# Self-attention's weights and values kept in float32, each head on 32 columns of TensorE, with one PSUM bank reserved for turning queries and keys

## The diff under test

The exponentials are no longer split: v4 and probs are float32, and v4 has 32 columns for each head, 16 of values and 16 of ones. Each head of a quad writes 32 partitions of one of two banks, whose other half takes the turning back, once for four heads instead of once for two. The low parts of weights and values and the sum of two parts go. The bank this frees is psT, in which keys and queries are turned, one after the other; the scoring for maxima keeps its two banks. The maxima are split by ScalarE and GpSimd instead of VectorE; steps of the turn are moved; the last turning of batch 0 and a layer norm move from self-attention's start into cross-attention's end.

```diff
-        self.psT = self.psS = psQK
+        self.own_bank = psT is not None
+        self.psT = [psT, psT] if self.own_bank else psS
+        self.psQK = [psT, psS[0]] if self.own_bank else psS
...
+    def high_maxima(self, act, b, half):
+        self.wait_maxima(act, b, half)
+        self.nc.scalar.activation(self.maxima_columns(half, 0), self.maxima_of(half), ACT.Copy).then_inc(self.mhi_done, 1)
+    def low_maxima(self, pool, b, half):
+        pool.wait_ge(self.mhi_done, 2 * b + half + 1)
+        self.nc.gpsimd.tensor_tensor(self.maxima_columns(half, self.PAIRS), self.maxima_of(half),
+                                     self.maxima_columns(half, 0).bitcast(F32), ALU.subtract).then_inc(self.mlo_done, 1)
...
+    def turn_qk(self, pe, b, u, half):
...
+            if not self.own_bank:
+                wait(pe, self.max_done, self.ROUNDS * b + 4 * u)
+            elif u > 0:
+                pe.wait_ge(self.qT_done, self.QUADS * b + u)
+        elif self.own_bank:
+            pe.wait_ge(self.kT_done, self.QUADS * b + u + 1)
...
-                 (4, 1): ("maxima",), (5, 0): ("turn2",), (6, 0): ("round8",), (6, 1): ("round10",)}
+                 (4, 1): ("maxima",), (5, 0): ("turn2",), (6, 0): ("round8",), (6, 1): ("round10",), (7, 1): ("turn3",)}
...
-    PHI_LAG, PV_LAG, COPY_LAG, BACK_LAG, NORM_LAG = 1, 3, 5, 6, 9
-    TURN_X, QK, TURN_O, PROJECT_O = 2, (4, 5), 8, 9
-    TURN_QK = (7, 10, 13, 16)
-    MAXIMA = (8, 11, 14, 17)
-    VALUES, SPLIT_VALUES = 11, (17, 19)
+    COLS = 2 * DH
+    PV_LAG, COPY_LAG, BACK_LAG, NORM_LAG = 3, 7, 8, 9
+    TURN_X, QK, TURN_O, PROJECT_O = 1, (3, 4), 8, 9
+    TURN_QK, COPY_QUERIES = (6, 8, 11, 14), (7, 9, 12, 15)
+    FIRST_PAIR, FIRST_MAXIMUM, SECOND_PAIR = (7, 10, 13, 16), (8, 11, 14, 17), (9, 12, 15, 18)
+    X_LOW, QK_LOW = 2, (4, 5)
+    SPLIT_M, TURN_M, SAVE_M = (13, 19), (14, 20), (15, 21)
+    VALUES, SPLIT_VALUES = 11, (16, 22)
...
-        v4 = sb("v4", [P, NQ, HEADS, 2 * ROWS], F32R)
+        v4 = sb("v4", [P, NQ, HEADS, COLS])
-        p_hi = sb("p_hi", [P, RING, NQ, SQ], F32R)
-        p_lo = sb("p_lo", [P, RING, NQ, SQ], F32R)
...
-        psQK2, psOT, psE, psO, psB = banks("psQK", 2), banks("psOT"), banks("psE", 2), banks("psO"), [banks("psB0"), banks("psB1")]
+        psS2, psT, psOT, psE, psO = banks("psS", 2), banks("psT"), banks("psOT"), banks("psE", 2), [banks("psO0"), banks("psO1")]
...
-                        nc.gpsimd.tensor_tensor(p_lo[:, r], probs[:, r], p_hi[:, r].bitcast(F32),
-                                                ALU.subtract).then_inc(plo_done, 1)
...
-                        nc.scalar.activation(p_hi[:, pair].rearrange("p r t q -> p (r t q)"),
-                                             probs[:, pair].rearrange("p r t q -> p (r t q)"), ACT.Copy).then_inc(phi_done, 2)
...
-                nc.vector.tensor_reduce(num[:], out[:, :, 0:2 * DH].rearrange("p n (u d) -> p n d u", u=2),
-                                        AX.X, ALU.add).then_inc(num_done, 1)
...
-                        n = 4 * (h % 2)
-                        for part in (p_hi, p_lo):
-                            for t in range(NQ):
-                                last = nc.tensor.matmul(psO[:, 0:SQ], v4[:, t, h, :], part[:, h % RING, t, :],
-                                                        start=(n == 0), stop=(n == 7))
-                                n += 1
-                        last.then_inc(pv_done, 1)
...
+                        pe.wait_ge(exp_done, HEADS * b + h + 2)
...
+                        for t in range(NQ):
+                            for s in range(2):
+                                own = slice(COLS * (h % 4 + s), COLS * (h % 4 + s + 1))
+                                last = nc.tensor.matmul(psO[quad % 2][own, 0:SQ], v4[:, t, h + s, :], probs[:, (h + s) % RING, t, :],
+                                                        start=(t == 0), stop=(t == NQ - 1), skip_group_check=True)
+                                if t == NQ - 1:
+                                    last.then_inc(pv_done, 1)
```

More of the change, by code:

```diff
@@ L192, in __init__, with use_banks @@
         self.mT_done = sem("mT_done")
-    def use_banks(self, psX, psQK2, psV, psM):
-        psQK = [psQK2[:, n * BANK:(n + 1) * BANK] for n in range(2)]
-        self.psX, self.psQK, self.psQK2, self.psV, self.psM = psX, psQK, psQK2, psV, psM
-        self.psT = self.psS = psQK
+    def use_banks(self, psX, psS2, psV, psM, psT=None):
+        psS = [psS2[:, n * BANK:(n + 1) * BANK] for n in range(2)]
+        self.psX, self.psS, self.psS2, self.psV, self.psM = psX, psS, psS2, psV, psM
+        self.own_bank = psT is not None
+        self.psT = [psT, psT] if self.own_bank else psS
+        self.psQK = [psT, psS[0]] if self.own_bank else psS
     def layernorm(self, dve, b):
@@ L239, in maxima_columns, with maxima_of, wait_maxima @@
         return self.mz[:, half, :, :].rearrange("p t (s n) -> p t s n", s=2)[:, :, :, own]
-    def split_maxima(self, dve, b, half):
[L242 to L250, removed]
+    def maxima_of(self, half):
+        own = slice(half * self.HEADS // 2, (half + 1) * self.HEADS // 2)
+        return self.negmax[:, :, own].rearrange("p t (g s) -> p t s g", s=2)
+    def wait_maxima(self, eng, b, half):
+        eng.wait_ge(self.max_done, self.HEADS * b + (half + 1) * self.HEADS // 2)
+        if isinstance(b, int) and b == 0:
+            eng.wait_ge(self.zeros_done, 1)
+        wait(eng, self.m_turned, 2 * b + half - 1)
+    def high_maxima(self, act, b, half):
[5 more added lines that the diff above has]
+                                     self.maxima_columns(half, 0).bitcast(F32), ALU.subtract).then_inc(self.mlo_done, 1)
+    def split_maxima(self, dve, b, half):
+        self.wait_maxima(dve, b, half)
+        self.nc.vector.tensor_copy(self.maxima_columns(half, 0), self.maxima_of(half)).then_inc(self.mhi_done, 1)
         dve.wait_ge(self.mhi_done, 2 * b + half + 1)
-        self.nc.vector.tensor_tensor(self.maxima_columns(half, PAIRS), source,
+        self.nc.vector.tensor_tensor(self.maxima_columns(half, self.PAIRS), self.maxima_of(half),
                                      self.maxima_columns(half, 0).bitcast(F32), ALU.subtract).then_inc(self.mlo_done, 1)
@@ L309, in project_qk @@
             pe.wait_ge(self.wlo_done, 1)
-        wait(pe, self.max_done, self.ROUNDS * b)
+        if self.own_bank and t == 0:
+            wait(pe, self.qT_done, self.QUADS * b)
+        else:
+            wait(pe, self.max_done, self.ROUNDS * b)
         self.project(t, self.psQK[t], slice(0, 2 * self.D)).then_inc(self.qk_done, 1)
[L314 to L326, removed]
+    def turn_qk(self, pe, b, u, half):
+        if half == 0:
+            if isinstance(b, int) and b == 0 and u == 0:
+                pe.wait_ge(self.identr_done, 1)
+            pe.wait_ge(self.qklo_done, 2 * self.NQ * (b + 1))
+            if not self.own_bank:
[4 more added lines that the diff above has]
+            pe.wait_ge(self.kT_done, self.QUADS * b + u + 1)
+        x4 = (self.k4, self.q4)[half]
+        for g in range(2):
+            for t in range(self.NQ):
+                pair = x4[:, t, 4 * u + 2 * g:4 * u + 2 * g + 2].rearrange("p h a d -> p (h a d)")
+                last = self.nc.tensor.transpose(
+                    self.psT[half][:, (self.NQ * g + t) * P:(self.NQ * g + t + 1) * P].bitcast(F32R), pair, self.identr[:])
+        last.then_inc(self.turned, 1)
     def rows(self, s):
@@ L650, in turn @@
                             split_values(i - 1, j + 1)
-                    if not scoring:
+                    if not scoring and j + 1 < NJ:
                         prepare(j, 1)
@@ L1036, in prepare @@
                             pe.wait_ge(prep.mT_done, 1)
-                        prep.turn_qk(pe, 0, int(step[4:]))
+                        for half in range(2):
+                            prep.turn_qk(pe, 0, int(step[4:]), half)
                     elif step[:5] == "round":
@@ L1294, in _ @@
         def _(pool):
[L1295 to L1304, removed]
+            nc.gpsimd.memset(v4[:, :, :, DH:COLS], 1.0).then_inc(constants, 1)
             def turn(i, start, heads, finish):
                 for k in range(HEADS):
-                    if k == 4 and isinstance(i, int) and i == 1:
-                        constants_of(1)
                     if k == 10 and start:
                         prep.add_bias(pool, i)
[L1312 to L1318, removed]
-                        nc.gpsimd.tensor_tensor(p_lo[:, r], probs[:, r], p_hi[:, r].bitcast(F32),
-                                                ALU.subtract).then_inc(plo_done, 1)
+                    found = prepared(i, k, SPLIT_M, start, heads)
+                    if found:
+                        prep.low_maxima(pool, *found)
             turns(pool, turn)
@@ L1327, in turn @@
                 for k in range(HEADS):
-                    found = behind(i, k, COPY_LAG, heads, finish)
[L1329 to L1334, removed]
```

(82 more changed lines are left out.)

93 lines of the change are left out of this document (24 added, 69 removed).

## What the kernel has to compute

```python
x = x + cross_attention(layernorm(x), ctx)          # not touched
q, k, v = [einsum('bnc,hc->bnh', layernorm(x), W).reshape(4, 256, 16, 16) for W in (Wq, Wk, Wv)]
weight = softmax(einsum('bimd,bjmd->bmij', q * s, k * s))      # s = 16 ** -0.25
a = einsum('bmij,bjmd->bimd', weight, v).reshape(4, 256, 256)
x = x + einsum('bnh,ch->bnc', a, Wout) + bout
x = x + routed_ffn(layernorm(x))                     # not touched
```

## Where the time went without the edit

| | before |
|---|---|
| median of 3 runs | 719.34 us (713.02 to 721.23) |
| the profiled execution | 713.1 us, span 710.9 us |
| mean granted clock of TensorE | 0.982 |
| TensorE busy (matmul) | 650.6 us, 92% |
| TensorE busy (weight load) | 538.9 us, 76% |
| VectorE busy | 500.1 us, 70% |
| ScalarE busy | 365.0 us, 51% |
| GpSimd busy | 336.8 us, 47% |
| first and last scoring matmul of self-attention | 264.0 and 398.0 us |

### Its profile

How to read it: one execution, slowest core, us unless ns; L and a number is a source line. 1 busy time by engine, 2 the same in 40 slices (tenths; PEclk the granted TensorE clock), 3 DMA queues, 4 the chain that set the end, 5 groups by cost and what they waited for, 6 DMA issues and landing times. The chain is left out here.

```text
span 710.9 us, 11519 instructions
## 1 busy us (share of the span) xinstructions
PE 650.6 (92%) x3742; PEld 538.9 (76%) x3742; DVE 500.1 (70%) x818; ACT 365.0 (51%) x586; POOL 336.8 (47%) x246
## 2 busy tenths in 40 slices
PE   4979999999998978788888779999999999999997
PEld 3669989989897876677776657888788777777775
DVE  3846775576777767876767738888788634688864
ACT  2367766666846637586767534232222233244452
POOL 2478859949846336565657312222222133143331
PEclk9989999999999999999999999999999999999999
DMA  7395647747726400000000012111111343477632
GB/s 255 109 334 196 264 154 263 265 163 254 265 93 219 157 16 19 1 2 1 0 0 1 0 38 59 44 44 44 45 45 45 104 134 118 143 232 219 224 99 73
DMA packets 33463, 84.29 MB, mean 119 GB/s; under 512 B 5136, under 2 KB 12880, under 8 KB 33424
## 3 DMA queue, kind: packets, MB, share of 16 engines
q1 hardware_dynamic: 33424, 83.78, 35.1%
HBM read 82.45 MB, written 1.31 MB: 118 GB/s over the span
## 5 line engine op out<-in xcount | busy, mean ns | idle before, releaser
L871 POOL TENSOR_TENSOR xa_probs<-xa_probs,xa_mask 128x512 f32<-128x512 f32 x64 | 91.3, 1448 | 46.0 <-ACT xa_probs L602 41.5
L1833 POOL TENSOR_TENSOR fx_w_lo<-fx_w_raw,fx_w_hi 128x512 fp32r<-128x512 f32 x31 | 43.0, 1386 | 141.2 <-ACT fx_w_hi L1778 141.2
L1319 POOL TENSOR_TENSOR sa_p_lo<-sa_probs,sa_p_hi 128x512 fp32r<-128x512 f32 x62 | 79.4, 1298 | 50.3 <-ACT sa_p_hi L1349 50.3
L2018 DVE SCALAR_TENSOR_TENSOR ff_G<-ff_psG,ff_bgate,ff_G 128x1024 f32<-128x1024 f32 x32 | 41.1, 1283 | 48.1 <-PE ff_psG L1871 37.1
L716 DVE TENSOR_TENSOR xa_pT_lo<-xa_psP,xa_pT_hi 128x512 fp32r<-128x512 f32 x64 | 41.2, 684 | 47.2 <-ACT xa_pT_hi L610 47.1
L1782 ACT ACTIVATE ff_G<-ff_psU,ff_bup 128x1024 f32 (+1 forms) x32 | 35.7, 1116 | 65.5 <-PE ff_psU L1871 65.5
L876 POOL TENSOR_TENSOR xa_vals_lo<-xa_vals_raw,xa_vals_hi 128x1024 fp32r<-128x1024 f32 x24 | 61.0, 2540 | 12.4 <-ACT xa_vals_hi L592 12.4
L1843 POOL TENSOR_TENSOR ff_d_lo<-ff_d_raw,ff_d_hi 128x256 fp32r<-128x256 f32 x32 | 33.6, 1052 | 66.3 <-ACT ff_d_hi L1789 66.3
L610 ACT ACTIVATE xa_pT_hi<-xa_psP 128x512 fp32r<-128x512 f32 x64 | 34.7, 595 | 50.2 <-PE xa_psP L929 50.2
L2024 DVE TENSOR_TENSOR ff_h_lo<-ff_G,ff_h_hi 128x1024 fp32r<-128x1024 f32 x32 | 41.0, 1283 | 20.9 <-ACT ff_h_hi L1792 19.1
L732 DVE TENSOR_SCALAR_CACHE_REDUCE xa_S<-xa_psS 128x512 f32<-128x512 f32 x64 | 42.2, 682 | 8.6 <-PE xa_psS L947 8.4
(11 more groups left out here) (352 smaller groups left out, 1755.7 us busy)
## 6 DMA issues: line engine op xcount, KB each, us to landing
xa_mask<-in_mask SPq DMA_DIRECT2D x32, 512.0 KB, 4.2
xa_vals_raw<-in_ctx_ SPq DMA_DIRECT2D x32, 512.0 KB, 3.6
ff_scores<-fs_scratch SPq DMA_DIRECT2D x64, 256.0 KB, 3.3
xa_keysT_raw<-in_ctxT SPq DMA_DIRECT2D x30, 512.0 KB, 3.6
fx_w_raw<-in_up_gate SPq DMA_DIRECT2D x32, 256.0 KB, 2.6
ff_d_raw<-in_down SPq DMA_DIRECT2D x32, 128.0 KB, 2.9
X<-in_x SPq DMA_DIRECT2D x4, 256.0 KB, 7.2
xa_vals_raw<-in_ctxT SPq DMA_DIRECT2D x2, 512.0 KB, 7.8
```

Source lines behind the costliest of these rows:

```text
L871: nc.gpsimd.tensor_tensor(probs[:, j % 2, q, :], probs[:, j % 2, q, :], mask[:, j % 2, q, :], ALU.mult).then_inc(masked, 1)
L1319: nc.gpsimd.tensor_tensor(p_lo[:, r], probs[:, r], p_hi[:, r].bitcast(F32), ALU.subtract).then_inc(plo_done, 1)
L1833: nc.gpsimd.tensor_tensor(w_lo[:, s], w_raw[:, s], w_hi[:, s].bitcast(F32), ALU.subtract).then_inc(wlo_done, 1)
L2018: nc.vector.scalar_tensor_tensor(row(c), psG[:], bgate[:, c:c + 1], row(c), ALU.add, ALU.mult).then_inc(gated, 1)
```

## Forecast, written ahead of the run

It took TensorE, busy 103.9 of self-attention's 125 us, and its 21 us idle as what counts. Overlapping: -5 -6 -10 -2 = -23; in sequence: +14 -6 -10 -2 = -4; it took -15: 704 us, range 689 to 720.

## Timing with the edit

Faster: a run takes 3.6% less time than it did.

The changed kernel takes 692.91 us (median of 6 runs, 685.84 to 698.28), the kernel before 714.79 us (median of 6, 709.21 to 721.23). The ratio is 0.9644, 95% interval 0.9587 to 0.9702: 3.6% or some 25 us faster (from 21 to 30). Two of the changed kernel's runs, disturbed ones, are left out of the ratio.

A forecast was written before the change was run, and what follows sets the result against it.

The forecast's parts named there:

- GpSimd's low parts and ScalarE's rounding are taken off engines that are not the bound: Self-attention: removing GpSimd's 75.6 us of low parts and ScalarE's rounding only shortens the way from exponentials to product.
- The bank of its own: Self-attention: removes the 0.53 us wait for maxima before keys are turned; half of TensorE's 21 us idle back, -10 us.
- Neighbouring heads on different columns overlap: Product of weights and values: a head's second pass runs beside its neighbour's first, 1.0 us a pair, -5 us.
- the case in sequence: Product: eight float32 passes a pair follow each other, 1.6 us, +14 us over 32 pairs; all terms then give -4.
- The turning back halves: Turning back in self-attention: from 64 transposes to 32, two taking 0.4 us, so -6 us.
- The start: Start, where zeros and ones of the values are set: may give 2 us more.
- The hedge: Whole kernel: between -23 us overlapping and -4 in sequence, overlap at least in part held likelier, -15 us taken.
- the overlapping case: Whole kernel, if passes on different columns overlap: -5 -6 -10 -2 = -23 us; held likelier, at least in part.
- The clock: Self-attention: a lower granted clock than the present 0.97 would, like slow sequential passes, turn the result to the slower side.

The follow-up runs named there:

- the splitting as load: Changed kernel with ScalarE's rounding and GpSimd's subtraction of the weights put back, products waiting for the exponentials alone: 714.18 us, ratio 0.9975 to the kernel before.
- the splitting put back: Changed kernel with ScalarE's rounding and GpSimd's subtraction put back, float32 products waiting for the low part without reading it: 712.99 us, ratio 0.9977 to the kernel before.

## Afterwards

### Why the prediction was wrong on the size of the gain and on its cause

It said 704 us, from 689 to 720, and faster by over 1% with a chance of 0.66. The kernel became faster, and 692.9 us lies in that range. But the gain is 3.6% or 25 us, where 15 us were forecast (704 against the 719.3 us of three runs; against the 714.8 us of six it would be 11), and the largest part of it came from a term that the sum put at nothing.

**The main cause of the outcome** is that GpSimd's 62 subtractions for the low parts of the weights, 1.3 us each, are gone, with two more on VectorE. The kernel before with nothing but these left out, its products taking the high part twice, went from 715.6 to 698.4 us, ratio 0.978, which is 16 of the 25 us. Part of both figures is granted clock: at a like mean clock it is some 11 (697.2 against 708.4 us) of some 22 us (685.8 against 708.4). With the subtractions made but waited for by no product the kernel took 713.0 us on a chip where before took 717.3 (0.993). So about 10.6 us of the 16 are load; at most the other 5 are waiting, and at a like clock no waiting shows (708.7 against 708.4 us). The load acts through VectorE. Beside GpSimd's subtractions many of VectorE's instructions that read and write SBUF alone are held up: splitting the maxima took 603 ns and 175 without the neighbour, splitting the values 601 and 285, the layer norm's scaling 897 and 406. The layer norm's statistics (411 and 413) and the reducing of maxima out of PSUM (1,223 both times) are not held up. In that stage VectorE had 99.3 us of work before and 81.2 without the subtractions. These instructions stand in the same queue as the copying of keys and the maxima for which TensorE waits: TensorE's idle time in the stage fell by 6.4 us with this alone, from 21.8 to 15.5, its wait for copied keys from 4.7 to 1.9 us; with the subtractions made but unused they were 21.3 and 4.7 again. What share of the gain in time runs through VectorE, and what through the clock, which was higher where TensorE was idle less, isn't separated.

The Trainium skill, in "SBUF — State Buffer", section "Who interferes with whom", has this as a rule: GpSimd's only pair of SBUF ports is VectorE's second, whoever issues first holds it for a whole instruction; an instruction of VectorE with two SBUF inputs, or in a mode with two ports (copies can enter one), contends with GpSimd for it, while one with at most one SBUF input outside such modes does not. With that rule the trace agrees: 603 and 175 ns for a copy, 601 and 285 for a subtraction of two SBUF tiles, against 411 and 413 for the statistics of one SBUF tile and 1,223 unchanged for the reduction out of PSUM.

Point by point:

- **GpSimd's low parts and ScalarE's rounding are taken off engines that are not the bound, so they only shorten the way to the product.** This step failed. It read GpSimd's 74.8 busy of 125 us as harmless because TensorE was the busier engine. GpSimd's work was off the path, its hold on VectorE was not. The sum had no term for it; leaving out the subtractions alone gave 16 us, 11 at a like clock. The trace of the kernel before had the sign: VectorE's split of 16 elements a partition at over 600 ns.
- **The bank of its own gives back half of TensorE's 21 us of idle time, 10 us.** This step failed too. The idle time did fall, by 7.3 us, but it fell by 6.4 with the old banks once the subtractions were left out. With its own bank TensorE waits 8.3 us for keys to be copied. Going back to shared banks in the changed kernel cost 16 to 19 us, but with steps that had to be moved and with up to 8.5 us of it clock; the bank's worth against the old order of steps wasn't isolated. Between the kernel without low parts and the changed one, a middle batch went from 34.3 to 32.65 us in the mean of two: 1.65 us for the bank, the cheaper products and all the rest together.
- **Neighbouring heads on different columns overlap, and a pair takes 1.0 us, -5 us.** The size was right, 0.99 us, the reason was not. With the order turned so that neighbours lie on the same 32 columns, a pair still took 0.99 us and the kernel 692.0 us. A float32 product on 32 columns of the array cost half of the one on 128 columns that the prediction took its price from, 0.216 against 0.43 us for 256 columns streamed; so the case in sequence, priced at 1.6 us a pair and +14 us, was never there.
- **The turning back halves, -6 us.** TensorE's busy time in it went from 12.5 to 6.7 us, 5.8 less: right.
- **The start may give 2 us more.** The first scoring began 3.7 us earlier, but kernels with the old start began it up to 4.3 us earlier as well; the term is not shown.
- **The hedge.** The sum for the overlapping case was -23 us, close to the 25 measured; weighting it with the case in sequence, -4, gave -15. The closeness of -23 is luck: 16 of the 25 us (11 of 22 at a like clock) came from what had been given nothing.
- **The clock.** It was named only as a way to lose. It rose, from 0.97 to 0.99 in the stage, and is part of the gain.

What stays open: the last 9 to 10 us (ratio 0.978 to 0.964) came from the shorter products, half the turnings back, ScalarE's rounding gone, the splitting of maxima moved off VectorE, the moved steps and the bank, together. 5.4 of them fall in the last batch's scorings, where no next batch is prepared and the bank plays no part. They were not separated further. Nor is it shown whether the lower clock in the slower kernels is a consequence of TensorE's idle time or adds to it on its own.

### What to carry to other kernels

An engine with slack is not free to load: before calling GpSimd's work off the path, compare VectorE's mean times for small SBUF instructions with what the same sizes cost where GpSimd is idle: 16 elements at 600 ns instead of 175 were a sign of blocking that no wait named. Test "off the path" both ways, work made but unused and work not made at all; the difference between the two is the load, the rest is the wait. Compare runs of a like granted clock before laying all of a difference to the mechanism. A total close to the measured one, from a sum that lacks the main term, is not an explained result; turning the order of four matmuls was enough to show that one of its reasons did not hold.

### What the runs showed that had not been expected

- A float32 product that streams 256 columns, with a stationary operand of 128 rows and 32 columns, took 0.216 us, and its two records began 7 to 14 ns apart; with 64 rows and 128 columns the two records of one of 512 columns began 0.43 us apart. The Trainium skill, in "FP8 and Floating Point Precision", section "TensorE Precision Notes", gives true float32 four passes through the array. At 128 columns this agrees, two records of 0.43 us for 512 columns being 4 cycles a column at 2.4 GHz; at 32 columns the trace shows half, 0.216 us for 256 or 2 cycles a column, and there the measurement decides.
- Instructions of 4 elements a partition took 0.89 to 1.27 us beside a GpSimd instruction between SBUF tiles and 0.16 us without, a factor of up to 8.
- Kernels whose TensorE is idle more in this stage mostly had more time at the lower clock level there: 3.4 us in the changed kernel (14.6 idle), 6.8 in the kernel before (21.8), 13.7 in it with the low part made but unused (21.3), 20.5 with shared banks (25.2), 23.9 with the splitting as load (22.8), 27.9 with the splitting put back (27.1). The losses of the last three therefore hold some clock beside the mechanism that they were made to show.
